# ScalarE copies the next gather indices behind its copy of xs_in, and the carry and the fold move forward in the order

### Which function is being tuned?

```python
eh = relu(e_feat @ en1_w.T + en1_b)                    # E x 128
w_e = (eh @ en2_w.T + en2_b).reshape(-1, D, D)         # E x 32 x 32
for _ in range(STEPS):                                 # 6
    msg = einsum('ei,eio->eo', out[src], w_e)          # gather by src
    agg = segment_sum(msg, dst, n_nodes) + conv_bias   # sum by dst
    m = relu(agg)
    h = _gru_cell(m, h, gru_wih, gru_whh, gru_bih, gru_bhh)
    out = h
```

### What was edited?

ScalarE, and no longer VectorE, copies the next indices of a buffer, directly behind its copy of `xs_in`. On VectorE the carry (`part_c`) stands at the head of the second batch of a turn, ahead of the first select and spread. On TensorE the fold stands behind unit 3 of the first batch, not behind unit 5, and `x_sums` behind unit 4 in both batches. ScalarE's order follows.

```diff
@@ -600,11 +600,12 @@
                     nc.scalar.activation(eh[v][:, a * K:b * K], eh_ps[g % 2][:, 0:(b - a) * K], ACT.Relu)\
                         .then_inc(eh_ready, 1)
 
-            def xs_copy(n, u):
+            def xs_copy(n, u, batch):
 
                 act.wait_ge(xs_made, n + 1)
                 act.wait_ge(xm_ready, n * 2 + 2)
                 nc.scalar.copy(xs_in[u][:, :, :], xg[u][:, :, :]).then_inc(xs_copied, 1)
+                nc.scalar.copy(idx_now[u][:, :], src_sb[:, bass.ds(batch * TB, TB)]).then_inc(idx_staged, 1)
 
             def xs_out(n, u):
 
@@ -657,21 +658,17 @@
                     g_out(n, u, 1)
                     relu(n + 1, 1 - u, (1,))
                     g_out(n, u, 2)
-                    xs_copy(n, u)
+                    xs_copy(n, u, j * 2 + u + 2)
                     g_out(n, u, 3)
+                    if u == 0 and follows:
+                        slots_out(j - 1, j - 1)
                     relu(n + 1, 1 - u, (2,))
                     g_out(n, u, 4)
-                    if u == 1:
-                        xs_out(n, u)
-                        stage_mask(u, n + 2)
+                    xs_out(n, u)
+                    stage_mask(u, n + 2)
                     g_out(n, u, 5)
-                    if u == 0 and follows:
-                        slots_out(j - 1, j - 1)
                     relu(n + 1, 1 - u, (3,))
                     g_out(n, u, 6)
-                    if u == 0:
-                        xs_out(n, u)
-                        stage_mask(u, n + 2)
                 sum_out(j)
 
             def turn(s, j, follows):
@@ -680,19 +677,15 @@
                     n = s * BATCHES + j * 2 + u
                     for q in range(3):
                         g_out(n, u, q)
-                    xs_copy(n, u)
+                    xs_copy(n, u, j * 2 + u + 2)
                     g_out(n, u, 3)
-                    g_out(n, u, 4)
-                    if u == 1:
-                        xs_out(n, u)
-                        stage_mask(u, j * 2 + u + 2)
-                    g_out(n, u, 5)
                     if u == 0 and follows:
                         slots_out(m - 1, j - 1)
+                    g_out(n, u, 4)
+                    xs_out(n, u)
+                    stage_mask(u, j * 2 + u + 2)
+                    g_out(n, u, 5)
                     g_out(n, u, 6)
-                    if u == 0:
-                        xs_out(n, u)
-                        stage_mask(u, j * 2 + u + 2)
                 sum_out(m)
 
             first_turn(0, False)
@@ -879,11 +872,6 @@
                     xm[u][:, ts, :, :], xg[u][:, ts, :].unsqueeze(3).broadcast_to([P, k, D, SLOTS]),
                     mask_ps[u][:, ts, :].unsqueeze(2).broadcast_to([P, k, D, SLOTS]),
                     ALU.mult).then_inc(xm_ready, 1)
-
-            def stage_idx(u, j):
-
-                nc.vector.tensor_copy(idx_now[u][:, :], src_sb[:, bass.ds((j * 2 + u + 2) * TB, TB)])\
-                    .then_inc(idx_staged, 1)
 
             def select(n, u, w, first):
 
@@ -924,17 +912,16 @@
 
                     dve.wait_ge(g_made, n * UNITS + UNITS)
                     dve.wait_ge(staged, n + 1)
+                    if u == 1 and follows:
+                        part_c(s, j - 1)
                     if not first:
                         select(n, u, 0, first)
                     wait_gathered(m, u, 0, first)
                     spread(u, 0)
-                    if u == 1 and follows:
-                        part_c(s, j - 1)
                     select(n, u, 2, first)
                     wait_gathered(m, u, 1, first)
                     dve.wait_ge(order_fetch, n + 1 if first else n * 2 - (BATCHES - 2))
                     spread(u, 1)
-                    stage_idx(u, j)
                     picks(n + 2, u, (m + 2) * 16)
                     if u == 1:
 
@@ -1265,17 +1252,14 @@
                     if goes_on:
                         fetch(n + 1, v, SKIP, True)
                     g_unit(n, u, 3)
+                    if u == 0 and follows:
+                        fold(j - 1)
                     edge_network(n + 1, v, (2,))
                     g_unit(n, u, 4)
-                    if u == 1:
-                        x_sums(n, u, j)
+                    x_sums(n, u, j)
                     g_unit(n, u, 5)
-                    if u == 0 and follows:
-                        fold(j - 1)
                     edge_network(n + 1, v, (3,))
                     g_unit(n, u, 6)
-                    if u == 0:
-                        x_sums(n, u, j)
                     if goes_on:
                         fetch(n + 1, v, SKIP + 1, True)
                 slot_sums(j * 2, j)
@@ -1294,19 +1278,16 @@
                         fetch(n + 1, v, 0, False)
                         fetch(n + 1, v, 1, False)
                     g_unit(n, u, 3)
+                    if u == 0 and follows:
+                        fold(m - 1)
                     g_unit(n, u, 4)
-                    if u == 1:
-                        x_sums(n, u, m)
+                    x_sums(n, u, m)
                     if goes_on:
                         fetch(n + 1, v, 2, False)
                     g_unit(n, u, 5)
-                    if u == 0 and follows:
-                        fold(m - 1)
                     g_unit(n, u, 6)
                     if goes_on:
                         fetch(n + 1, v, 3, False)
-                    if u == 0:
-                        x_sums(n, u, m)
                 slot_sums(s * BATCHES + j * 2, m)
 
             pe.wait_ge(parts_ready, 1)
```

### What does the profiler show before the change?

The page is one execution under the profiler, slowest core; times in us unless marked ns, Lnnn a source line. Parts: engine busy times, 40 slices in busy tenths (PEclk is TensorE's granted clock), DMA queues, the critical chain, the costliest instruction groups (busy, mean ns, idle before and its releaser), DMA issues.

```text
span 4795.1 us, 118196 instructions
## 1 busy us (share of the span) xinstructions
PE 4357.7 (91%) x39995; PEld 3887.6 (81%) x39995; DVE 3522.3 (73%) x5807; ACT 1930.2 (40%) x4489; POOL 3522.2 (73%) x3635
## 2 busy tenths in 40 slices
PE   7899889779999979999989999998999997999997
PEld 6788888668888868888868888887888886888886
DVE  7666665468888768878867787876888776877776
ACT  3444444434444434444433444443444443434443
POOL 5777777667777767777767777776777776777775
PEclk8999999889999989999989999998999998999998
DMA  4344444334444434444433444433444443444443
GB/s 106 103 111 106 111 106 105 98 83 107 114 109 114 109 75 113 110 113 107 114 83 105 109 107 112 111 105 82 107 114 109 115 108 77 110 108 115 107 108 81
DMA packets 341890, 501.52 MB, mean 105 GB/s; under 512 B 136890, under 2 KB 291292, under 8 KB 341864
## 3 DMA queue, kind: packets, MB, share of 16 engines
q1 hardware_dynamic: 189566, 436.55, 31.1%
q0 software_dynamic: 115904, 59.57, 8.6%
q10 hardware_dynamic: 36394, 5.07, 0.6%
HBM read 438.76 MB, written 62.13 MB: 104 GB/s over the span
## 4 chain that ended last, share of the span: by engine, by line
PE 62%; POOL 14%; DVE 11%; issue 9%; DMA 2%; ACT 1%; DVEq 0%; POOLq 0%; ACTq 0%
PE g_ps L1202 27%; POOL xg L484 14%; PE eh_ps L1186 9%; PE slot_bank L1236 8%; PE cand_ps L1186 8%; PE slot_bank L1219 6%; DVE xm L878 5%; DVE kept L896 2%; PE slot_bank L1246 2%; PE cand_ps L1126 2%; DMA xg<-node_table,idx_now 1%; DVE carry L913 1%; PE slot_bank L1239 1%; DVE carried L912 1%; DVE sum_t L914 1%
## 5 line engine op out<-in xcount | busy, mean ns | idle before, releaser
L484 POOL DMA_INDIRECT xg<-node_table,idx_now x3472 | 3373.4, 972 | 1176.1 <-issue 1127.3
L1202 PE MATMUL g_ps<-xm,eh 128*128 128x224 f32 x9672 | 2216.1, 367 | 113.0 <-DVE xm L878 112.4
L1202 PEld LDWEIGHTS g_ps<-xm,eh 128*128 128x128 f32 x9672 | 1765.3, 193 | 260.0 <-issue 144.2
L625 ACT COPY g_sb<-g_ps 128x448 f32<-128x448 f32 (+1 forms) x2604 | 1346.1, 524 | 1527.6 <-PE g_ps L1202 1526.4
L878 DVE TENSOR_TENSOR xm<-xg,mask_bank 128x1344 f32<-128x1344 f32 x744 | 1240.1, 1667 | 289.5 <-DMA xg<-node_table,idx_now 263.9
L1186 PE MATMUL cand_ps<-h_parts,pick 128*128 128x416 f32 (+1 forms) x2976 | 777.8, 384 | 11.1 <-DVE pick L855 11.1
L896 DVE TENSOR_TENSOR kept<-cand_ps,chunk_mask 128x416 f32<-128x416 f32 x744 | 435.6, 589 | 425.8 <-PE cand_ps L1186 390.0
L901 DVE TENSOR_REDUCE xg<-kept 128x64 f32<-128x832 f32 x682 | 695.8, 1020 | 23.3
L896 DVE TENSOR_TENSOR kept<-eh_ps,chunk_mask 128x416 f32<-128x416 f32 x620 | 353.1, 589 | 338.3 <-PE eh_ps L1186 314.8
L1186 PE MATMUL eh_ps<-h_parts,pick 128*128 128x416 f32 (+1 forms) x2480 | 560.0, 368 | 22.8 <-DVE h_parts L844 22.8
L1186 PEld LDWEIGHTS cand_ps<-h_parts,pick 128*128 128x128 f32 x2976 | 553.1, 191 | 17.9 <-DVE h_parts L844 11.2
(11 more groups left out here) (142 smaller groups left out, 1882.8 us busy)
## 6 DMA issues: line engine op xcount, KB each, us to landing
eh<-eh_rows SPq DMA_DIRECT2D x311, 832.0 KB
lo_now<-lo_rows SPq DMA_DIRECT2D x374, 256.0 KB
xg<-node_table,idx_now POOLq DMA_INDIRECT x3472
eh_rows<-eh SPq DMA_DIRECT2D x63, 832.0 KB, 4.0
attr<-attr_t SPq DMA_DIRECT2D x63, 214.5 KB
slot_rows<-slot_sb ACTq DMA_DIRECT2D x186, 22.8 KB
node_table<-mh SPq DMA_DIRECT2D x42, 64.0 KB
agg<-slot_rows,row_idx POOLq DMA_INDIRECT x150, 2.4
```

What stands on the lines that cost most here:

```text
L484: pool.indirect_dma_start(xg[u][:, t, :], None, table, bass.IndirectOffsetOnAxis(ap=idx_now[u][:, t:t + 1], axis=0))\
L625: nc.scalar.copy(g_sb[:, :, t:t + k, :], g_ps[q % G_BANKS][:, 0:k * TC].rearrange("k (t i r) -> k i t r", i=D, r=SLOTS))\
L1202: last = nc.tensor.matmul(g_ps[q % G_BANKS][:, (t % 2) * TC:(t % 2 + 1) * TC], eh[u][:, t * K:(t + 1) * K], xm[u][:, t, :, :].rearrange("p ...
```

### How fast was the old version?

| | |
|---|---|
| time, median of 3 runs | 4799.63 us (4799.42 to 4805.0) |
| the profiled execution: its own time / its span | 4796.88 us / 4795.1 us |
| TensorE matmul busy | 4357.7 us (91%) |
| VectorE busy | 3522.3 us (73%) |
| GpSimd busy | 3522.2 us (73%) |
| ScalarE busy | 1930.2 us (40%) |
| mean granted TensorE clock | 0.961 of full speed |
| chain that ended last: TensorE / GpSimd / VectorE / issue | 62% / 14% / 11% / 9% |

### Faster or slower?

Faster: a run takes 0.73% less time than it did.

The changed kernel takes 4763.86 us, the median of 6 runs (4762.53 to 4771.87), against 4799.52 us before, also of 6 (4795.53 to 4806.17). The ratio is 0.9927 with a 95% interval of 0.9914 to 0.9939: 35.7 us less. The profiled execution took 4764.64 us, with a span of 4762.8 us against 4795.1.

What follows compares the result with a forecast made beforehand. The fold's wait for the carry bound the loop before, GpSimd's gathers after; 7 us plus 3 us a step made 50 us over five steps, of which 45 us were taken off: 4755 us, range 4715 to 4788.

Steps and rivals of the forecast that it cites:

- The fold's wait set the pace of the old turn: Batch-pair loop, steps 1 to 5: matmul stream sets the pace; fold waits 1.08 us a turn for the carry's sum.
- The gathers become the bound: GpSimd in the batch-pair loop: 18 gathers fill 22.97 us, almost no slack, so 167 us from matmuls alone isn't expected.
- What a step wins: Each of steps 1 to 5: 10 us, 50 us over five steps; 45 us taken off.
- 7 us of idle time between the gathers: GpSimd, per step: idle 166.6 us, all but some 7 us explained by 0.30 us behind each of 531 gathers; winnable.
- 3 us by which VectorE trails the last one: End of each of steps 1 to 5: VectorE trails the landed rows by some 3 us, counted as won.
- nothing for shorter gathers: Index copy leaves VectorE, but no gain counted from gathers that were stretched (1.18 us).
- nothing for step 0: Step 0 issues 22 gathers a turn, is already bound by them, and gives nothing.
- The way to the other side: Indices wait for ScalarE's xs_in copy; gathers 0.3 us later in 155 turns: 47 us lost, 4825 us; slower by over 0.2%: 0.06.

### Why was the prediction right, and which of its terms were not?

Moving carry and fold forward in the order takes 1.26 us out of TensorE's turn (22.96 to 21.70 us), but the gathers that GpSimd issues need nearly as long as the old turn, so only 35.7 us of the possible 195 us show. What did show in steps 1 to 5 came mainly from gathers that got shorter (3.4 us a step) and from VectorE trailing the last gather less (2.5 us a step). Both halves of the first sentence were measured: with one gather in nine left out in steps 1 to 5 the old order still takes 22.97 us a turn (4781.3 us in all), and the new order 21.70 us (4584.2 us).

*The fold's wait set the pace of the old turn.* Right. The prediction saw the fold wait 1.08 us a turn for the carry, and saw that the carry could run in VectorE's idle time ahead of its select. The new order alone, with the index copy left where it was, took 4766.6 us (ratio to the kernel before 0.9918, interval 0.9895 to 0.9941), the same as the whole change (0.9927) within the interval. In the undisturbed turns the fold now waits for nothing. The turn even lost 0.18 us more than the wait; 0.08 us of this is in the fold's four matmuls, which take 0.43 us where they took 0.51, and the rest wasn't traced.

*The gathers become the bound.* Right, and it was the step that kept the forecast at 4755 us and not near 4630. GpSimd was 73% busy, which looks like room; what counted was the 0.30 us behind each gather, which isn't in that share. A gather of 0.969 us and a gap of 0.305 us, 18 times, are 22.93 us a turn, against 22.96 us for the fold's cycle; after the change a gather takes 0.963 us, which makes 22.82. From the first gather of a step to the end of its last, steps 1 to 5 took 711.7 us on average before and 708.3 us after.

*What a step wins.* Here the total was closer than its terms, and that is partly luck. The prediction gave each of steps 1 to 5 a win of 10 us (7 us of idle time between the gathers and 3 us by which VectorE trails the last one), nothing for shorter gathers and nothing for step 0; it took 45 us off, and 35.7 us were measured. In the two traced executions a step won 5.2 us, half of its forecast, and 6.2 us were won before step 1 began. The start of step 1 and the end of step 5, where VectorE splits the new features into two parts, lie in its timeline, before and then after, at:

```profile
985.44 0.98 DVE L844 TENSOR_TENSOR h_parts<-mh,cand 128x800 fp32r<-128x800 f32 x1
...
4784.29 0.98 DVE L844 TENSOR_TENSOR h_parts<-mh,cand 128x800 fp32r<-128x800 f32 x1
```

```profile
979.27 0.98 DVE L837 TENSOR_TENSOR h_parts<-mh,cand 128x800 fp32r<-128x800 f32 x1
...
4752.06 0.98 DVE L837 TENSOR_TENSOR h_parts<-mh,cand 128x800 fp32r<-128x800 f32 x1
```

Five steps took 3798.85 us and now take 3772.79, that is 26.1 us or 5.2 us a step; 6.2 us were won before step 1 began (985.44 - 979.27). Of these, 4.0 us can't be credited to the change: the program's first gather started at 41.35 us before and at 37.36 after, and in the traces of four further kernels, two of the old order and two of the new, it starts at 37.3 to 38.5 us. The 2.2 us left are step 0's own: its gathers were busy 3.9 us less (670.6 and 666.7 us), and the last spread ended 1.7 us later behind the last gather.

- The term of 7 us of idle time between the gathers of a step was the one that failed: next to nothing of it was won. It was read from 531 gathers of one step, as what was left above 0.30 us for each. That step had the most of it: counted gap by gap, 4.8 us lay above 0.305 us there and 0 to 1.3 us in the other four steps; and 0.30 is itself rounded (a typical gap is 0.305 us, which makes 2.7 us over 531). After the change 1.3 us a step are left on average, as many as before (1.5).
- Most gathers take 944 ns and some are stretched to more. The prediction counted no gain from these, and that was wrong by 3.4 us a step: time above 945 ns per gather fell from 14.2 to 10.8 us a step. This is the larger part of what a step won.
- The term of 3 us by which VectorE trails the gathers at a step's end nearly held, with 2.5 us: the last spread ended 8.6 us after the last gather on average, and now 6.1 us. The two wins make 5.9 us; 0.7 us of them went again between the last spread and the start of the next step (38.0 and 38.8 us on average). Step 3 shows the trailing, before and then after:

```profile
3216.96 0.94 POOL L484 DMA_INDIRECT xg<-node_table,idx_now  x1 [0.30 <-issue]
...
3225.49 1.79 DVE L878 TENSOR_TENSOR xm<-xg,mask_bank 128x1568 f32<-128x1568 f32 x1
```

```profile
3199.80 0.95 POOL L484 DMA_INDIRECT xg<-node_table,idx_now  x1 [0.30 <-issue]
...
3205.73 1.79 DVE L871 TENSOR_TENSOR xm<-xg,mask_bank 128x1568 f32<-128x1568 f32 x1
```

*The way to the other side.* The fear was that the next indices, ready only behind ScalarE's copy of xs_in, would delay gathers (47 us lost, 4825 us; 47 us on 4800 would be 4847, so some 22 us of gain are in that figure unsaid). It did not come. With the index copy moved alone the time was unchanged (4805.4 against 4801.2 us, interval of the ratio 0.9994 to 1.0017). In the changed kernel 20.3 us of the gathers' idle time is put down to that copy, but this includes the 0.30 us that stands behind every gather anyway, and the total idle time didn't grow (933.3 to 925.1 us).

Why the stretch fell is settled only in part. Over steps 1 to 5 the time above 945 ns per gather was 70.7 us before and 53.9 us after the whole change, 55.8 us with the index copy moved alone and 65.8 us with the order alone. In the last two a typical gather took 947 ns and not 944, which by itself makes some 5 us of these figures. So both halves shorten the gathers, and the copy more. Moved alone it gained no time, so shorter gathers are no gain while the fold sets the turn. How much of the fall is due to the copy itself, and how much to the moments at which VectorE's pick (the 0/1 matrix that it makes for the fetch) then meets a gather, was not tried.

### What carries over to other kernels?

Where two engines take nearly the same time for a turn, the chain of waits names only one of them; add up the other one's instructions with the gaps that each brings, and see how far it lies behind the first. That distance is a first estimate of the gain, and no firm limit: here it was 0.03 us a turn (22.96 and 22.93), some 5 us over 155 turns, but the steps won 26 us, since the gathers got shorter too. To learn which of the two binds, leave out a part of one's work and see whether the turn moves. A wait that an instruction causes by standing late in program order is cheap to remove, if the engine that must run it earlier is idle there.

### What did the runs show of the hardware?

How long a gather takes depends on when VectorE's pick (0.75 us, from a bf16 tile) starts within it. In the kernel before, picks that started 300 to 450 ns after a gather's start went with 241 ns of stretch on average (111 picks), and those at 0 to 150 ns with 35 ns (3 picks; after the change 38 such picks went with 32 ns). The kernel before, steps 1 to 5: over its 143 picks that started in the first 450 ns of a gather, the gather ended 0.12 us behind the pick in the median. GpSimd and VectorE of that kernel:

```profile
2706.12 1.19 POOL L484 DMA_INDIRECT xg<-node_table,idx_now  x1 [0.30 <-issue]
...
2706.45 0.75 DVE L855 TENSOR_SCALAR pick<-lo_now,part_f 128x1024 fp32r<-128x1024 bf16 x1
```

The gather ended at 2707.31, 0.11 us behind the end of the pick at 2707.20. The Trainium skill, "SBUF — State Buffer", section "SBUF: two separate sides", says that GpSimd can't write its descriptors while VectorE runs an operation in a mode with two ports; this trace agrees with a block that lasts to the end of the pick, though it doesn't show by itself in which mode the pick runs. That section names fp32 copies between SBUF tiles as such operations too; taking the small index copy (int32, 0.17 us) alone off VectorE changed nothing in the time here (4805.4 us against 4801.2).

TensorE's clock fell after the waits for gathered rows. The stretches of step 3 after the change, the columns being the busy time of TensorE's matmuls and weight loads, VectorE, ScalarE and GpSimd, then the granted clock, the share of the DMA engines and GB/s:

```profile
2832.00:2856.00 24.00, 22.59 (x210) 19.76 (x208) 17.08 (x24) 10.10 (x25) 18.21 (x20) 1.00 0.40 107
2856.00:2878.00 22.00, 21.38 (x189) 18.98 (x190) 17.48 (x24) 7.17 (x20) 16.60 (x18) 0.84 0.39 110
2878.00:2900.00 22.00, 22.00 (x209) 19.72 (x207) 18.95 (x30) 9.78 (x25) 16.73 (x18) 1.00 0.42 116
```

The turn behind two waits of TensorE (0.90 us ahead of a matmul at 2854.47 and 1.13 us at the fold at 2856.62) ran at 0.84 of full speed, a mix of the levels 2.4 and 1.2 GHz, and the next at 1.00 again. The Trainium skill, "TensorE: Matmul & The Clock Gate", section "HAM oscillation — how this bites in real kernels", describes that a wait for a transfer lets the clock fall, so that the next stretch starts cold; the trace agrees, though TensorE waited here for VectorE, which had waited for the rows. In steps 1 to 5 after the change, 29 of the 43 falls of the clock lie behind such a pair of waits, and the others around the ends and starts of steps; the clock was at 1.2 GHz for 390 us of these steps, against 225 us before. What it cost wasn't measured by itself, but the gathers set the time: TensorE's matmuls were 75.7 us longer busy in a run that was 32.3 us shorter in its span.
